# Eight graph batches on one core: the last wide aggregate in chunk order instead of half order

## What was changed

For k = 7 the 48 matmuls are ordered as for k = 0: chunk by chunk, in each chunk term by term, and for each term first one half of the columns and then the other. The sums, the weights loaded and the semaphores are the same; what moves is the place in the order at which the halves end (`agg_done`), at which chunks are given back (`a_freed`) and at which the second half of the features is waited for (`stat_ready`).

```diff
                 last = len(terms) - 1
-                if k == 0:
+                if k in (0, 7):
                     steps = [(c, i, h) for c in range(CH) for i in range(len(terms)) for h in range(2)]
                 else:
                     steps = [(c, i, h) for h in range(2) for c in range(CH) for i in range(len(terms))]
```

## What the kernel has to compute

```python
# x: (8, 1024, 64), adj: (8, 1024, 1024)
x = _layernorm(x + _L0_gnn_ref(...))   # adj @ x, then tanh(... @ W1) @ W2
x = _layernorm(x + _L1_gnn_ref(...))   # adj @ (x @ weight)
x = _layernorm(x + _L2_gnn_ref(...))   # three times relu(adj @ (h @ W + b)), then a projection
x = _layernorm(x + _L3_gnn_ref(...))   # the same with other weights; its third aggregate is k = 7
```

## Baseline

| | |
|---|---|
| time, median of 3 runs | 784.64 us (784.42 to 785.64) |
| the profiled execution | 784.62 us, span 782.8 us |
| TensorE matmuls busy | 749.9 us, 96% |
| VectorE busy | 326.9 us, 42% |
| ScalarE busy | 288.6 us, 37% |
| GpSimd busy | 92.8 us, 12% |
| share of the chain that ended last: TensorE, VectorE, ScalarE | 84%, 9%, 3% |
| TensorE's waits, three longest: on `a_lo` L539, on `stat` L545, on `feat_lo` L557 | 16.0, 7.4, 2.9 us in total |

### One profiled run, no edit

One profiled execution on the slowest core, in us unless ns is written; L12 is line 12 of the kernel. 1 busy time (PEld: TensorE's weight loads), 2 busy tenths in 40 slices (PEclk: granted clock), 3 DMA queues, 4 the chain that ended last, 5 costly groups with the idle time before them and its releaser, 6 DMA issues.

```text
span 782.8 us, 9497 instructions
## 1 busy us (share of the span) xinstructions
PE 749.9 (96%) x3764; PEld 627.2 (80%) x3764; DVE 326.9 (42%) x587; ACT 288.6 (37%) x497; POOL 92.8 (12%) x62
## 2 busy tenths in 40 slices
PE   4789999999999999999999999999998999999997
PEld 3568888888778888888867888888886888888886
DVE  5744322331894331332398422333259533224213
ACT  6453221321585321232467422222248532223211
POOL 0122001000242100100034200010023220010000
PEclk9899999999999999999999999999999999999998
DMA  9640000000516000000060600000032000000000
GB/s 357 261 184 1 1 1 0 1 1 1 211 33 264 5 1 1 1 0 1 4 226 29 255 1 0 1 1 1 1 139 103 14 1 0 1 2 1 1 0 28
DMA packets 9977, 41.74 MB, mean 53 GB/s; under 512 B 2256, under 2 KB 2384, under 8 KB 5840
## 3 DMA queue, kind: packets, MB, share of 16 engines
q1 hardware_dynamic: 9936, 41.13, 13.8%
HBM read 39.03 MB, written 2.10 MB: 53 GB/s over the span
## 4 chain that ended last, share of the span: by engine, by line
PE 84%; DVE 9%; ACT 3%; issue 2%; DMA 1%; SPq 0%; ACTq 0%; DVEq 0%
PE agg L805 66%; PE den L740 8%; PE agg L740 5%; DVE a_lo L539 5%; PE den L728 5%; DVE stat L545 2%; ACT a_hi L385 2%; DMA raw<-adj_t 1%; DVE ln_q L614 0%; PE den L783 0%; DVE feat_lo L557 0%; ACT work L417 0%; ACT work L432 0%; DVE work L605 0%; DVE w_whole L596 0%
## 5 line engine op out<-in xcount | busy, mean ns | idle before, releaser
L805 PE MATMUL agg<-a_hi,stat 128*128 128x512 f32 x1280 | 413.4, 395 | 23.4 <-DVE a_lo L539 16.0
L805 PEld LDWEIGHTS agg<-a_hi,stat 128*128 128x128 f32 x1280 | 238.6, 189 | 78.8 <-issue 18.5
L805 PE MATMUL agg<-a_lo,stat 128*128 128x512 f32 x768 | 291.8, 394 | 0.0
L805 PEld LDWEIGHTS agg<-a_lo,stat 128*128 128x128 f32 x768 | 145.5, 190 | 30.7
L417 ACT ACTIVATE work<-agg 128x512 f32<-128x512 f32 x80 | 47.2, 594 | 198.6 <-PE agg L805 198.6
L805 PE MATMUL agg<-a_hi,xstat 128*128 128x512 f32 x256 | 101.0, 394 | 0.0
L805 PE MATMUL agg<-a_lo,xstat 128*128 128x512 f32 x256 | 100.2, 392 | 0.0
L479 ACT ACTIVATE stat<-work 128x512 fp32r<-128x512 f32 x64 | 40.5, 632 | 121.2 <-DVE work L567 121.2
L740 PEld LDWEIGHTS den<-w_whole,work 128*128 128x128 f32 x640 | 77.4, 192 | 5.0 <-ACT work L417 2.2
L740 PE MATMUL den<-w_whole,work 128*128 128x64 f32 (+1 forms) x640 | 76.9, 273 | 0.9 <-ACT work L417 0.9
L567 DVE TENSOR_TENSOR work<-den,bias 128x512 f32<-128x512 f32 x32 | 22.2, 693 | 129.4 <-PE den L740 129.4
(11 more groups left out here) (58 smaller groups left out, 483.9 us busy)
## 6 DMA issues: line engine op xcount, KB each, us to landing
raw<-adj_t SPq DMA_DIRECT2D x32, 1024.0 KB, 6.9
x_in<-x SPq DMA_DIRECT2D x8, 256.0 KB, 10.6
xt<-x_feat SPq DMA_DIRECT2D x8, 256.0 KB, 2.6
out<-spare SPq DMA_DIRECT2D x8, 256.0 KB, 2.1
work<-weights SPq DMA_DIRECT2D x1, 384.0 KB, 7.3
w_whole<-whole SPq DMA_DIRECT2D x1, 352.0 KB, 9.2
bias<-biases SPq DMA_DIRECT2D x1, 352.0 KB, 9.6
mk<-mask SPq DMA_DIRECT2D x8, 4.0 KB, 1.9
```

The source lines that it names most:

```text
L805: ins = nc.tensor.matmul(agg[s][:, cols(h)], stationary[:, c, at], src[s][:, c, cols(h)], start=(c == 0 and i == 0), stop=(c == CH - 1 and ...
```

## Expected

TensorE (96% busy) was taken to bound the kernel, except at the joints, where a chain starting on ScalarE decides. 784.64 + 0.72 (three joints) + 0.6 (end) = 786.0 us, between 785.1 and 786.9.

## Timing with the edit

Run time stayed within half a per cent, up by 0.19%.

| | before | after |
|---|---|---|
| time, median of 16 runs each | 784.62 us (784.0 to 785.64) | 786.19 us (785.2 to 786.83) |
| ratio, 95% interval | | 1.0019 (1.0012 to 1.0025) |
| span of the profiled execution | 782.8 us | 784.9 us |
| TensorE matmuls busy | 749.9 us | 751.5 us |

A forecast was written before the change was run, and what follows sets the result against it.

The forecast's parts named there:

- the adjacency copies would start 0.24 us later: Slot 0 at each joint: ScalarE's copies start near 197.49, not 197.25, delaying TensorE; three joints pay 0.72 us.
- the end would move by about 0.6 us: Kernel end: the dense layer's first-half conversion now starts about 775.14, lasts 0.60, moving the last chain to the store.
- 1.32 forecast: Whole kernel: 0.72 us at three joints plus 0.6 us at the end, added to 784.64.
- a change within 0.2%: Whole kernel: time stays within 0.2% of before, given chance 0.56.
- a slower kernel beyond it: Whole kernel: slower by over 0.2%, given chance 0.37.
- the earlier release of the chunks: Last aggregates: chunks released up to 18 matmuls (4.1 us) sooner gain nothing, as ScalarE stands in take_aggregate.
- a faster aggregate: Rival, eight aggregates: same-weight matmuls or smoother release win 0.3 us each, 2.4 us, 783.6 us; over 0.2% faster 0.07.

## Afterwards

### Why the prediction was right

The main cause of the slowdown is that the first half of the last aggregate is now complete one matmul ahead of the second, so that its conversion on ScalarE, hidden before under 24 matmuls of the second half, stands behind the aggregate. TensorE pays for it with 0.25 us at each of the three joints, where one batch pair hands over to the next, and with 0.62 us at the end of the kernel. With only the last chunk put back half by half, which ends the first half three matmuls early, the wait at the joints fell from 1.56 us back to the 1.31 us of before, and the new wait of 0.46 us ahead of the last dense layer was gone; the kernel took 785.24 us, against 784.26 for the kernel before beside it.

- The prediction said that the adjacency copies would start 0.24 us later at each of the three joints, because two conversions in a row hold ScalarE 0.96 us, and that TensorE would feel all of it. The two conversions held it 0.97 us, and TensorE's wait for the next features grew by 0.25 us at each joint. With the chunk order in slot 1 alone (785.41 us) the wait was 1.31 us at all three joints, as before: it is slot 0's conversions that count there.
- It said that the end would move by about 0.6 us, one conversion. It moved by 0.62 us, a wait of 0.46 us plus the 0.16 us by which matmuls in a row overlap in the records. With the chunk order in slot 1 alone the same wait of 0.46 us was there, so the end hangs on slot 1.
- Three times 0.25 and 0.62 make 1.37 us, against 1.32 forecast. The medians are 1.57 us apart, with an interval of 0.9 to 2.0 us, which holds both. The prediction gave 0.56 to a change within 0.2% and 0.37 to a slower kernel beyond it; the ratio of 1.0019, interval 1.0012 to 1.0025, lies at that border.
- It said that the earlier release of the chunks, up to 18 matmuls sooner, would be worth nothing, since ScalarE's program puts the conversions ahead of the copies. This held: the four copies, 7.32 us in a row, began only behind the conversions. With two copies moved ahead of the conversions the kernel took 774.68 us in the chunk order and 774.85 us in the half order, against 784.26 us before. What stood in the way was ScalarE's program order, and once that is mended even the later release of the half order is early enough.
- It named a faster aggregate as the way in which the change could win, by matmuls in a row with the same weights. There was none: with the two copies moved ahead, 48 matmuls in a row took 10.90 us in the chunk order and in the half order.

### What to carry to other kernels

Before giving a buffer back sooner, look at what the engine that waits for it has in front of that wait in its own program: an earlier signal is worth nothing while the engine stands at something later. When the order of a loop over halves is changed, look also at when each half ends, since the work that hung on the first one was hidden only by the distance between them. And a short joint at which three waits follow each other can be worth more than a whole reordering of the long stage before it: here moving two copies gave 1.3%.

### What the runs showed of the hardware

A wait cost TensorE more than the idle time beside it. With the early copies in the half order, the way from the dense layer ahead of the first joint to the one behind it (186.02 to 243.86 us in its chain of waits, 57.84 us) is 3.38 us shorter than before (185.40 to 246.62 us, 61.22 us), while the three waits removed there show 1.31, 0.30 and 0.97 us, 2.58 in all. The pieces of the chain, before and then in the half order with the early copies:

```profile
185.40 1.78 PE den L740 x16
...
246.62 1.73 PE den L740 x16
```

```profile
186.02 1.78 PE den L742 x16
...
243.86 1.73 PE den L742 x16
```

The missing 0.80 us are three times about 0.27: a matmul in a row starts 0.16 us before the recorded end of the one in front of it, which a wait takes away, and the first pitch (from the start of one matmul to that of the next) behind a wait was 0.34 us (224.74 to 225.08 us before) where the next was 0.23. Three joints of 3.38 us, less a start that came 0.62 us later (186.02 less 185.40), make the 9.5 us between the two spans, 782.8 and 773.3 us.

Behind the features' wait at the joints two engines get in each other's way. Timeline after the change of GpSimd, which makes the last remainder, and of VectorE, which splits the next features, once beside it and once alone:

```profile
205.54 5.68 POOL L333 TENSOR_TENSOR a_lo<-raw,a_hi 128x2048 fp32r<-128x2048 f32 x1 [58.55 <-ACT a_hi L385]
...
206.71 5.14 DVE L545 TENSOR_TENSOR stat<-x_in,stat 128x256 fp32r<-128x256 f32 x2
...
219.83 0.75 DVE L545 TENSOR_TENSOR stat<-x_in,stat 128x256 fp32r<-128x256 f32 x2
```

Two instructions of one line and one shape took 5.14 us beside GpSimd and 0.75 us alone; those beside it ended 0.63 us after GpSimd had ended (211.85 and 211.22 us). In the two kernels with early copies they took 5.16 and 5.17 us beside it at this joint, but early enough that TensorE did not wait. The Trainium skill says in "GPSIMD Engine Reference", section "Key points", that GpSimd shares its SBUF interfaces with VectorE and contends with VectorE instructions that have two SBUF inputs; these have two, and the trace agrees. No run took GpSimd's part away, so what the joint would cost without the two meeting is open.
